# Moving the loads of the natural groups' stacks from SP to ACT, and reading row numbers for four sorted groups at once, in a graph-network kernel

## The chip, the cores and the metric

The kernel runs on 1 core of one Trainium2 chip. The metric is the device time of one execution in microseconds (us). The engines are PE (TensorE; PEld is its weight load), DVE (VectorE), ACT (ScalarE), POOL (GpSimd) and SP (SyncE, which here only issues DMAs). A "q" behind a name (SPq, ACTq) is that engine's own instruction queue, with register work, waits and DMA issues.

## The reference

There are 6250 nodes with 128 features, and 200000 edges with 16 features, sorted by destination. Three message-passing layers run one after the other, then an attention layer over the same edges; each of the two parts ends in a residual and a layer norm.

```python
for l in range(W1.shape[0]):                       # 3 layers
    msg_in = jnp.concatenate([x[src], edge_attr], axis=1)
    h = jax.nn.relu(msg_in @ W1[l] + b1[l]) @ W2[l] + b2[l]
    aggr = jax.ops.segment_sum(h, dst, num_segments=n) / denom
    x = x @ Wself[l] + bself[l] + aggr
...
x = _layernorm(x + _L0_gnn_ref(x, ...))
x = _layernorm(x + _L1_gnn_ref(x, ...))            # attention by edges
```

## The kernel before, in words

The edges are cut into 392 groups of 512 edges (4 tiles of 128). 224 groups are **sorted** ("S"): setup sorts their edges by source inside 14 domains of destinations, so that the rows of x for one tile come from one contiguous block of 128 rows, which a one-hot matmul picks apart. 168 groups are **natural** ("N"): they keep their order, and POOL gathers their rows with four indirect DMAs (L1162), one for each tile. For both kinds the term of the edge attributes is a matmul of a **stack** (three bf16 parts of the attributes, transposed) with the weights.

`message_pass(layer)` is run for layers 0, 1 and 2; the text calls them passes 0, 1 and 2. Pass 0 builds the stacks and one-hots and stores them in DRAM: `n_stream` for natural groups (128 KB each) and `s_stream` for sorted ones (328 KB). Passes 1 and 2 only load them again, into three slots `stkN` and four slots `streamS`. All three have one loop of 14 turns (one for each domain), and a turn has 28 units in the fixed order `PATTERN = "NSNSNSSNSNSNSS" * 2`: 12 N and 16 S. Each engine runs its own program over the same units, with fixed distances: at step u

- SP issues the four window loads `maxB<-x_parts` of unit u+8 if it is S (L1112), after a read of its four row numbers from `block_row` into registers (L1108) with a check of them (L1109), and then the load of the stored stack of unit u+6: `work<-s_stream` (L1140) or `work<-n_stream` (L1143).
- POOL gathers the rows of unit u if it is N (L1162), as soon as ACT has copied its indices (L1178).
- PE computes the terms of unit u+2 (L1294 and L1296 for S, L1281 for N), which wait for the stack and the windows, and sums unit u-2 into its destinations (L1324 for S, L1311 for N).
- DVE adds PE's term to the gathered rows of unit u+1 (L1357), splits messages into bf16 parts (L1379, L1370), and adds sums to `acc` (L1391, L1399).
- ACT makes the first bf16 part of unit u+1 (L1213), the second of unit u (L1218), and copies the indices of unit u+10 if it is N (L1178), once the message of the N unit six N units earlier, which had the same slot, has been made.

`hold` (L289 to L292) is a wait on a semaphore. SP holds a window load until PE has made the terms of the S unit four S units earlier (`s_terms_made`), an `s_stream` load until that unit's sums are made (`sums_made`), and an `n_stream` load until the terms of the N unit three N units earlier are made (`n_terms_made`). Each engine takes its own program strictly in order. `all_steps` (L1061 to L1074) writes the loop: some steps ahead, 13 turns of a hardware loop, whose end is a branch back (L1064), and the last turn. Each pass ends in a barrier of all engines, since the node update that follows needs the whole sum.

Of the kernel before, what the change touches and what calls it, by code (L numbers as in the profile page):

```python
# [15 lines left out]
N_NODES, N_EDGES, D, DE, N_LAYERS = 6250, 200000, 128, 16, 3  # L16
TILES = 4
# [18 lines left out]
S_GROUPS = S_EDGES // GROUP  # L36
# [9 lines left out]
LEAD = 32  # L46
# [17 lines left out]
def gnn_attention(nc, x, src, dst, edge_attr, W1, b1, W2, b2, Wself, bself, Wq, bq, Wk, bk, Wv, bv, out):  # L64
    ctx = ExitStack()
    with ctx:
        def sb(name, shape, dt=fp32):
            return ctx.enter_context(nc.sbuf_tensor(name, shape, dt))
# [4 lines left out]
        def sem(name):  # L73
            return ctx.enter_context(nc.semaphore(name))
# [17 lines left out]
        n_stream = nc.dram_tensor("n_stream", (N_GROUPS, P, GROUP), bf16, kind="Internal").ap()  # L92
# [16 lines left out]
        block_row = sb("block_row", [1, S_GROUPS * TILES], i32)  # L109
# [49 lines left out]
        stkN = work[:, :].bitcast(bf16)[:, stkN_at:stkN_at + 3 * GROUP].rearrange("p (s j f) -> p s j f", s=3, j=TILES)  # L159
# [129 lines left out]
        def hold(engine, semaphore, value):  # L289

            engine.wait_ge(semaphore, value)
            engine.sem_inc(s_tick, 1)  # L292
# [497 lines left out]
        n_stream_moved = [sem(f"n_stream_moved{n}") for n in range(3)]  # L790
# [9 lines left out]
        n_terms_made = sem("n_terms_made")  # L800
# [260 lines left out]
        def all_steps(engine, step, ahead, behind, begin=None):  # L1061
            for u in range(-ahead, behind):
                step(0, u)
            with engine.Fori(0, DOMAINS - 1) as it:  # L1064
                if begin is not None:
                    begin(it)
                for u in range(behind, UNITS + behind):
                    step(it, u)
            if begin is not None:
                begin(DOMAINS - 1)  # L1070
            for u in range(behind, UNITS + behind):
                step(DOMAINS - 1, u)
# [6 lines left out]
        def message_pass(layer):  # L1079
            first_layer = layer == 0  # L1080
            N0, S0, U0 = layer * N_GROUPS, layer * S_GROUPS, layer * TOTAL
# [10 lines left out]
            with nc.Block() as block:  # L1092
                @block.sync
                def _(sp):
                    def store_stream(v):
                        if v.is_s():
                            hold(sp, place_onehot_made, v.k + 1)
                            hold(sp, stack_copied, v.at + 1)
                            sp.dma_start(s_stream[bass.ds(v.k, 1), :, :].rearrange("a p w -> (a p) w"), streamS[:, v.slot, :]).then_inc(s_stream_moved[v.slot], 16)
                        elif v.is_n():  # L1100
                            hold(sp, stack_copied, v.at + 1)
                            sp.dma_start(n_stream[bass.ds(v.k, 1), :, :].rearrange("a p w -> (a p) w"),
                                         stkN[:, v.place % 3, :, :].rearrange("p j f -> p (j f)")).then_inc(n_stream_moved[v.place % 3], 16)

                    rows = [nc.sync.alloc_register(f"row{layer}_{j}") for j in range(TILES)]

                    def load_windows(v):
                        nc.sync.load(rows, block_row[0:1, bass.ds(v.k * TILES, TILES)])  # L1108
                        firsts = [nc.sync.snap(r, min_val=0, max_val=N_NODES - 1) for r in rows]  # L1109
                        hold(sp, s_terms_made, LEAD + S0 + v.k - 3)  # L1110
                        for j in range(TILES):
                            sp.dma_start(window[:, v.slot, j, :, :].rearrange("p k f -> p (k f)"), x_parts[bass.ds(firsts[j], P), :]).then_inc(s_windows_in[v.slot], 16)  # L1112

                    def load_first(v):
                        if v.is_s():
                            hold(sp, source_onehot_made, LEAD + v.k - 1)
                            lane, half = v.it * (S_PER // 2) + v.place // 2, v.place % 2
                            sp.dma_start(srel[:, v.bank, :], srel_rows[bass.ds(lane, 1), half * GROUP:(half + 1) * GROUP].to_broadcast([P, GROUP])).then_inc(s_sources_in[v.bank], 16)
                            load_windows(v)
                        elif v.is_n():  # L1120
                            hold(sp, stack_rows_made, LEAD + v.earlier(N_SLOTS) + 1)
                            edges = GROUP
                            start = (v.k + S_GROUPS) * GROUP
                            if isinstance(v.k, int) and v.k >= N_GROUPS - 2:
                                edges = (REST, GROUP)[v.k - (N_GROUPS - 2)]
                                start = (start, N_EDGES - GROUP)[v.k - (N_GROUPS - 2)]
                            sp.dma_start(attr[0:edges // TILES, v.slot, :], edge_attr[bass.ds(start, edges), :].rearrange("(p j) k -> p (j k)", j=TILES)).then_inc(n_attributes_in[v.slot], 16)

                    def step_first(it, u):
                        load_first(Unit(it, u + 5))  # L1130
                        store_stream(Unit(it, u))

                    def load_later(it, u):
                        v = Unit(it, u + 8)
                        if v.is_s():
                            load_windows(v)
                        v = Unit(it, u + 6)
                        if v.is_s():
                            hold(sp, sums_made, LEAD + U0 + v.earlier(4) + 1)
                            sp.dma_start(streamS[:, v.slot, :], s_stream[bass.ds(v.k, 1), :, :].rearrange("a p w -> (a p) w")).then_inc(s_stream_moved[v.slot], 16)  # L1140
                        elif v.is_n():
                            hold(sp, n_terms_made, LEAD + N0 + v.k - 2)
                            sp.dma_start(stkN[:, v.place % 3, :, :].rearrange("p j f -> p (j f)"),  # L1143
                                         n_stream[bass.ds(v.k, 1), :, :].rearrange("a p w -> (a p) w")).then_inc(n_stream_moved[v.place % 3], 16)

                    if first_layer:
                        all_steps(sp, step_first, 5, 1)
                        for s in range(4):
                            sp.wait_ge(s_stream_moved[s], (S_GROUPS // 4 + 1) * 16)
                        for s in range(3):  # L1150
                            sp.wait_ge(n_stream_moved[s], (N_GROUPS // 3 + 1) * 16)
                    else:
                        all_steps(sp, load_later, 8, 1)

                @block.gpsimd
                def _(pool):
# [18 lines left out]
                def _(act):  # L1175
# [4 lines left out]
                    def copy_s_index(v):  # L1180
                        hold(act, stack_rows_made, LEAD + v.earlier(4) + 1)
                        nc.scalar.activation(idxS[v.slot][:, :], eidxT[:, bass.ds(v.k, 1), :].rearrange("p a j -> p (a j)"), ACT.Copy).then_inc(s_index_copied, 1)

                    def copy_index(it, u):
                        v = Unit(it, u + 10)
                        if v.is_n():
                            copy_n_index(v)
                        v = Unit(it, u + 6)
                        if v.is_s() and first_layer:
                            copy_s_index(v)  # L1190

                    def stack_part(v, k):
                        rows = srow[:, v.u % 2, :, 3 * k * DE:3 * (k + 1) * DE].rearrange("p j (m f) -> p j m f", m=3)
# [38 lines left out]
                    def step(it, u):  # L1232
                        v = Unit(it, u + 2)
                        if v.on and first_layer:
                            stack_copy(v)
                        v = Unit(it, u + 1)
                        if v.on:
                            first_part(v)
                        ahead = Unit(it, u + 3)
                        if ahead.on and first_layer:  # L1240
                            stack_part(ahead, 0)
                        v = Unit(it, u)
                        if v.on:
                            second_part(v)
                        if ahead.on and first_layer:
                            stack_part(ahead, 1)
                        copy_index(it, u)

                    for u in range(0, 6):
                        if Unit(0, u).is_s() and first_layer:  # L1250
                            copy_s_index(Unit(0, u))
# [3 lines left out]
                    for u in range(-3, 0):  # L1255
                        v = Unit(0, u + 2)
# [867 lines left out]
```

## Time and profile before

| | |
|---|---|
| median of 3 runs | 6792.2 us (6791.8 to 6795.73) |
| the profiled execution's own time | 6793.06 us |
| its span | 6791.4 us |
| busy share of the span | PE 70%, PEld 57%, DVE 60%, ACT 40%, POOL 68% |
| pass 0 | about 318 to 2410 us |
| passes 1 and 2 | about 2537 to 3507 us and 3608 to 4579 us |

The shares are means over stages with different limits. Of SP no busy time is counted, since it only issues DMAs: what it does is seen in its timeline and in its waits. The two passes that the change touches most fill 1941 us of the span.

### The profile page before, as it was taken

How to read it: one execution, taken by the hardware profiler on the slowest of the kernel's cores; microseconds unless marked ns; L12 is line 12 of the kernel's file. 1: busy time of each engine (PE TensorE's matmuls, PEld its weight loads, DVE VectorE, ACT ScalarE, POOL GpSimd, SP SyncE). 2: the span in 40 equal slices, each digit the busy share in tenths (PEclk: the TensorE clock that was granted, in tenths of full speed). 3: DMA queues.
4: the chain of work that ended last, by engine and by line, in shares of the span. 5: the costliest groups of instructions: out<-in, count | busy, mean ns of one | idle time of the engine just before them, and what ended most of it. 6: DMA issues, size and time to landing. Idle time of an engine off the chain costs nothing. (4 is left out here: it accounts for less than half of the span.)

```text
span 6791.4 us, 178129 instructions
## 1 busy us (share of the span) xinstructions
PE 4740.1 (70%) x50910; PEld 3853.4 (57%) x50911; DVE 4105.5 (60%) x11937; ACT 2745.0 (40%) x7334; POOL 4647.4 (68%) x4681
## 2 busy tenths in 40 slices
PE   2056666566666647777775777775999998999996
PEld 2044444444444425555554555553778777777775
DVE  4655655555565566666664666666555555555556
ACT  2044444444444424444443444442333333333333
POOL 3177777777777747777756777762777777777773
PEclk6577777777777769999987999997555555555555
DMA  5145545455554428888866888873444444444444
GB/s 177 34 130 132 137 130 136 131 132 132 137 136 132 131 79 240 242 237 244 236 175 199 242 238 241 238 224 101 130 130 130 130 130 130 130 130 130 130 130 109
DMA packets 856092, 1066.83 MB, mean 157 GB/s; under 512 B 168056, under 2 KB 681639, under 8 KB 854648
## 3 DMA queue, kind: packets, MB, share of 16 engines
q1 hardware_dynamic: 677820, 637.62, 31.2%
q0 software_dynamic: 174032, 421.85, 24.4%
q8 instruction: 173, 2.83, 0.2%
q14 instruction: 375, 3.07, 0.1%
q10 hardware_dynamic: 3692, 1.45, 0.1%
HBM read 911.62 MB, written 145.98 MB: 156 GB/s over the span
## 5 line engine op out<-in xcount | busy, mean ns | idle before, releaser
L1162 POOL DMA_INDIRECT work<-gather_rows,idx x2016 | 2074.6, 1029 | 746.2 <-issue 576.8
L1724 POOL DMA_INDIRECT work<-kv_rows,idx x1568 | 1497.7, 955 | 515.1 <-issue 452.6
L1167 POOL DMA_INDIRECT extg<-ext_rows,idxS x896 | 889.8, 993 | 290.2 <-issue 271.1
L1798 PE MATMUL psB<-nodeT,shared 128*128 x3136 | 707.9, 388 | 38.3 <-ACT shared L1739 28.4
L1798 PEld LDWEIGHTS psB<-nodeT,shared 128*128 128x128 f32 x3136 | 659.7, 311 | 129.8 <-issue 127.9
L1324 PE MATMUL psG<-work,shared 128*128 128x272 fp8e4 x4032 | 637.7, 318 | 0.0
L1324 PE MATMUL psG<-work,maxB 128*128 128x272 fp8e4 x4032 | 627.1, 315 | 1.2 <-DVE maxB L1370 1.2
L1294 PE MATMUL psC<-wst,work 128*128 128x128 bf16 x1344 | 320.3, 238 | 390.6 <-DMA work<-s_stream 177.6
L1294 PE MATMUL psD<-wst,work 128*128 128x128 bf16 x1344 | 308.0, 229 | 379.1 <-DMA work<-s_stream 167.8
L1324 PEld LDWEIGHTS psG<-work,shared 128*128 128x128 bf16 x4032 | 439.4, 111 | 125.9
L1324 PEld LDWEIGHTS psG<-work,maxB 128*128 128x128 bf16 x4032 | 434.8, 110 | 125.2 <-issue 1.4
L1230 ACT ACTIVATE work<-psH 128x512 bf16<-128x512 bf16 x392 | 234.0, 597 | 599.3 <-PE psH L1271 568.5
L1218 ACT ACTIVATE shared<-work 128x512 bf16<-128x512 f32 x588 | 366.0, 622 | 236.8 <-DVE work L1379 235.4
L1218 ACT ACTIVATE maxB<-work 128x512 bf16<-128x512 f32 x588 | 366.3, 623 | 230.0 <-DVE work L1379 228.1
L1735 ACT ACTIVATE shared<-psA 128x256 f32<-128x256 f32 x392 | 150.1, 383 | 674.2 <-PE psA L1791 674.2
L1370 DVE TENSOR_TENSOR maxB<-work,maxB 128x512 bf16<-128x512 f32 x588 | 401.6, 683 | 0.3
L1370 DVE TENSOR_TENSOR shared<-work,shared 128x512 bf16<-128x512 f32 x588 | 401.4, 683 | 0.0
L1271 PE MATMUL psH<-ident_h,srow 128*128 128x128 bf16 x1568 | 189.3, 257 | 303.4 <-DVE srow L1419 303.1
L1296 PE MATMUL psC<-maxB,work 128*128 128x128 bf16 x4032 | 399.8, 241 | 0.0
L1294 PEld LDWEIGHTS psC<-wst,work 128*128 128x128 bf16 x1344 | 143.0, 106 | 450.8 <-issue 450.4
L1294 PEld LDWEIGHTS psD<-wst,work 128*128 128x128 bf16 x1344 | 137.0, 102 | 456.9 <-issue 456.0
L1409 DVE TENSOR_SCALAR work<-iotaD,extg 128x272 fp8e4<-128x272 f16 x896 | 288.5, 383 | 170.1 <-DMA extg<-ext_rows,idxS 169.5
(307 smaller groups left out, 11101.4 us busy)
## 6 DMA issues: line engine op xcount, KB each, us to landing
maxB<-x_parts SPq DMA_DIRECT2D x2688, 96.0 KB
work<-s_stream SPq DMA_DIRECT2D x448, 328.0 KB
s_stream<-work SPq DMA_DIRECT2D x224, 328.0 KB
work<-n_stream SPq DMA_DIRECT2D x336, 128.0 KB
work<-gather_rows,idx POOLq DMA_INDIRECT x2016
work<-srel_rows SPq DMA_DIRECT2D x224, 128.0 KB
work<-kv_rows,idx POOLq DMA_INDIRECT x1568
n_stream<-work SPq DMA_DIRECT2D x168, 128.0 KB
```

What stands on the lines that cost most here:

```text
L1162: nc.gpsimd.indirect_dma_start(msg[:, v.slot, j, :], None, gather_rows[0:N_NODES, :], bass.IndirectOffsetOnAxis(ap=idx[v.slot][:, j:j + 1] ...
L1167: nc.gpsimd.indirect_dma_start(extg[:, v.slot, j, :], None, ext_rows[:, :], bass.IndirectOffsetOnAxis(ap=idxS[v.slot][:, j:j + 1], axis=0) ...
L1218: nc.scalar.activation(parts_of(v)[:, 1, :, :], rest, ACT.Copy).then_inc(message_part1, 1)
L1230: nc.scalar.activation(out_rows, psH[:, 0:GROUP // 2].bitcast(bf16).rearrange("p (j f) -> p j f", j=TILES), ACT.Copy).then_inc(stack_copie ...
L1271: last = nc.tensor.transpose(psH[:, 0:GROUP // 2].bitcast(bf16)[:, j * P:(j + 1) * P], srow[:, v.u % 2, j, :], ident_h[:, :])
L1294: nc.tensor.matmul(total, stkS[:, v.slot, j, :], wst[:, layer, :], start=True, stop=False)
L1296: last = nc.tensor.matmul(total, ohs[:, v.slot, j, :], window[:, v.slot, j, k, :], start=False, stop=(k == 2))
L1324: last = nc.tensor.matmul(psG[:, 0:DWIN], whole[:, k, j, :], ohd[:, v.slot, j, :], start=(begins and k + j == 0), stop=(ends and k == 2 an ...
L1370: nc.vector.tensor_tensor(part(v, 2), rest_of(v), part(v, 1), ALU.subtract).then_inc(message_parts, 1)
L1409: last = nc.vector.tensor_scalar(ohd[:, v.slot, j, :], iotaD[:, :], extg[:, v.slot, j, DE:EXT], None, ALU.is_equal, saturate=False)
L1724: nc.gpsimd.indirect_dma_start(kv[:, u, j, :], None, kv_rows[0:N_NODES, :], bass.IndirectOffsetOnAxis(ap=idx[u][:, j:j + 1], axis=0)).then ...
L1798: last = nc.tensor.matmul(psB[:, j * WIN:(j + 1) * WIN], keysT[:, j * P:(j + 1) * P], nodeT[:, bass.ds(base, WIN)], start=True, stop=True)
```

## The change

In passes 1 and 2 SP no longer issues the loads of `n_stream`; ACT does, as the last thing of its step u, for unit u+6 as SP did, behind the same hold. For the first six units it issues them before anything else of the pass. In all passes SP reads row numbers for four sorted groups (16 registers) with one register load, and takes four of them for each group; the list is emptied where a turn of the loop begins, so that each turn makes four such loads for its 16 S units.

```diff
-                    rows = [nc.sync.alloc_register(f"row{layer}_{j}") for j in range(TILES)]
+                    rows = [nc.sync.alloc_register(f"row{layer}_{j}") for j in range(4 * TILES)]
+                    first_rows = []
+
+                    def forget_rows(it):
+                        first_rows.clear()
 
                     def load_windows(v):
-                        nc.sync.load(rows, block_row[0:1, bass.ds(v.k * TILES, TILES)])
-                        firsts = [nc.sync.snap(r, min_val=0, max_val=N_NODES - 1) for r in rows]
+                        if not first_rows:
+                            groups = min(4, S_GROUPS - v.k) if isinstance(v.k, int) else 4
+                            nc.sync.load(rows[0:groups * TILES], block_row[0:1, bass.ds(v.k * TILES, groups * TILES)])
+                            first_rows[:] = [nc.sync.snap(r, min_val=0, max_val=N_NODES - 1) for r in rows[0:groups * TILES]]
+                        firsts = [first_rows.pop(0) for _ in range(TILES)]
                         hold(sp, s_terms_made, LEAD + S0 + v.k - 3)
...
-                        elif v.is_n():
-                            hold(sp, n_terms_made, LEAD + N0 + v.k - 2)
-                            sp.dma_start(stkN[:, v.place % 3, :, :].rearrange("p j f -> p (j f)"),
-                                         n_stream[bass.ds(v.k, 1), :, :].rearrange("a p w -> (a p) w")).then_inc(n_stream_moved[v.place % 3], 16)
...
-                        all_steps(sp, step_first, 5, 1)
+                        all_steps(sp, step_first, 5, 1, forget_rows)
...
-                        all_steps(sp, load_later, 8, 1)
+                        all_steps(sp, load_later, 8, 1, forget_rows)
...
+                    def load_n_stack(v):
+                        if v.is_n() and not first_layer:
+                            hold(act, n_terms_made, LEAD + N0 + v.k - 2)
+                            act.dma_start(stkN[:, v.place % 3, :, :].rearrange("p j f -> p (j f)"),
+                                         n_stream[bass.ds(v.k, 1), :, :].rearrange("a p w -> (a p) w")).then_inc(n_stream_moved[v.place % 3], 16)
...
                         copy_index(it, u)
-
+                        load_n_stack(Unit(it, u + 6))
+
+                    for u in range(0, 6):
+                        load_n_stack(Unit(0, u))
```

SP's instructions inside the loop of passes 1 and 2, before, from the last window load of an S unit to the first of the next (an "ISA" row is register work, often with a wait; `block_row` is the table of row numbers in SBUF):

```order
L1112 DMA maxB<-x_parts 128x384
L291 ISA
L1140 ISA [waits sums_made]
L1140 DMA work<-s_stream 128x1312
L291 REGISTER_ALU
L1143 ISA [waits n_terms_made]
L1143 DMA work<-n_stream 128x512
L1108 ISA
L1108 TENSOR_LOAD block_row
L1109 ISA
L1112 ISA [waits s_terms_made]
L1112 DMA maxB<-x_parts 128x384
```

The same place in the changed kernel (L1119 is the window load, L1147 the load of `s_stream`):

```order
L1119 DMA maxB<-x_parts 128x384
L291 ISA
L1147 ISA [waits sums_made]
L1147 DMA work<-s_stream 128x1312
L291 REGISTER_ALU
L1119 ISA [waits s_terms_made]
L1119 DMA maxB<-x_parts 128x384
```

The load of `n_stream` with its wait has gone, and so has the register load with its check. Four times a turn the register load stands there still, as at the head of the loop, with two check instructions in place of one:

```order
L1064 ISA
L1114 TENSOR_LOAD block_row
L1115 ISA x2
L1119 ISA [waits s_terms_made]
L1119 DMA maxB<-x_parts 128x384
```

ACT's instructions inside the same loop, before, from the second part of one unit over the copy of indices to the first part of the next unit but one:

```order
L1218 ACTIVATE shared<-work 128x512 [waits message_rest]
L291 REGISTER_ALU
L1178 ISA [waits message_parts]
L1178 ACTIVATE idx<-srcT 128x4
L291 REGISTER_ALU
L1211 ISA [waits sums_made]
L1213 ACTIVATE maxB<-psD 128x512 [waits s_terms_made]
```

And in the changed kernel (L1227, L1181, L1220 and L1222 are the same work; L1198 is the moved load):

```order
L1227 ACTIVATE shared<-work 128x512 [waits message_rest]
L291 REGISTER_ALU
L1181 ISA [waits message_parts]
L1181 ACTIVATE idx<-srcT 128x4
L291 REGISTER_ALU
L1198 ISA [waits n_terms_made]
L1198 DMA work<-n_stream 128x512
L291 REGISTER_ALU
L1220 ISA [waits sums_made]
L1222 ACTIVATE maxB<-psD 128x512 [waits s_terms_made]
```

Three instructions more stand ahead of the first part. Before the loop ACT's pass begins with three issues of L1198, ahead of the first five copies of indices.

## Rows read from the trace of the kernel before

**Rows 1.** Windows of passes 0 and 1: PE, PEld, DVE, ACT, POOL busy us, clock, DMA share, GB/s.
```profile
318.00:2410.00 2092.00, 1280.68 (x12096) 980.01 (x12096) 1232.01 (x3220) 919.77 (x2346) 1577.24 (x1568) 0.74 0.50 132
2537.00:3507.00 970.00, 682.22 (x8960) 563.29 (x8960) 663.97 (x1302) 459.19 (x948) 690.82 (x672) 0.96 0.82 237
```

**Rows 2.** Waits of SP (us in total, times, longest), 2700 to 3300 us.
```profile
SPq L292 <- PE psG L1324: 7.0, 7, 1.7
```

**Rows 3.** Timeline of SP in pass 1: start us, us, issues.
```profile
3204.70 1.88 SPq L1112 DMA_DIRECT2D maxB<-x_parts  x4
3206.91 0.33 SPq L1140 DMA_DIRECT2D work<-s_stream  x1
3207.59 0.33 SPq L1143 DMA_DIRECT2D work<-n_stream  x1
3208.77 1.94 SPq L1112 DMA_DIRECT2D maxB<-x_parts  x4
...
3213.23 1.89 SPq L1112 DMA_DIRECT2D maxB<-x_parts  x4
3215.45 0.33 SPq L1140 DMA_DIRECT2D work<-s_stream  x1
3216.62 1.88 SPq L1112 DMA_DIRECT2D maxB<-x_parts  x4
```

**Rows 4.** Timeline of SP across the end of one loop turn.
```profile
2622.48 0.33 SPq L1140 DMA_DIRECT2D work<-s_stream  x1
2626.80 0.34 SPq L1143 DMA_DIRECT2D work<-n_stream  x1
```

**Rows 5.** Waits of PE, 2700 to 3300 us.
```profile
PE psD L1294 <- DMA work<-s_stream: 54.2, 50, 2.5
...
PE psC L1294 <- DMA work<-s_stream: 53.2, 34, 3.5
```

**Rows 6.** Groups of POOL in message passes 0, 1 and 2 (busy, mean ns, idle before).
```profile
L1167 POOL DMA_INDIRECT extg<-ext_rows,idxS x896 | 889.8, 993 | 290.2 <-issue 271.1 <-ACT idxS L1182 19.1
...
L1162 POOL DMA_INDIRECT work<-gather_rows,idx x672 | 690.8, 1028 | 260.6 <-issue 187.4 <-ACT idx L1178 73.3
...
L1162 POOL DMA_INDIRECT work<-gather_rows,idx x672 | 696.3, 1036 | 257.4 <-issue 189.4 <-ACT idx L1178 68.0
```

**Rows 7.** Waits of POOL for ACT in passes 1 and 2.
```profile
POOL work L1162 <- ACT idx L1178: 73.3, 69, 5.0
...
POOL work L1162 <- ACT idx L1178: 68.0, 64, 5.0
```

**Rows 8.** Timeline: last gather and last sum of passes 1 and 2.
```profile
3482.91 0.95 POOL L1162 DMA_INDIRECT work<-gather_rows,idx  x1 [0.30 <-issue]
...
3505.38 0.44 DVE L1399 TENSOR_TENSOR acc<-acc,psG 128x272 f32 x1 [2.34 <-PE psG L1324]
...
4556.68 0.95 POOL L1162 DMA_INDIRECT work<-gather_rows,idx  x1 [0.30 <-issue]
...
4577.90 0.44 DVE L1399 TENSOR_TENSOR acc<-acc,psG 128x272 f32 x1 [2.34 <-PE psG L1324]
```

**Rows 9.** Register loads: ns min/median/max; 4 on SP, 12 on DVE, and DVE's checks.
```profile
L1108 SPq TENSOR_LOAD <-block_row x672: 294/299/569, 318.0 to 4559.2; - x168
...
L1349 DVEq TENSOR_LOAD <-base_row x42: 846/851/1454, 354.1 to 4518.0; - x42
...
L1351 DVEq FUSED_REGOPS  x84: 101/214/239, 356.2 to 4519.5; - x84
```

**Rows 10.** Two DMA issues of ACT, after message pass 2.
```profile
L1641 ACTq DMA_DIRECT2D srow<-in_L_gnn_Wv x1: 448/448/448, 4579.2 to 4579.2; - x1
...
L1642 ACTq DMA_DIRECT2D srow<-in_L_gnn_bk x1: 925/925/925, 4579.7 to 4579.7; - x1
```

**Rows 11.** DMA rate in 40 slices of 2700 to 3300 us.
```profile
GB/s 249 249 256 256 203 221 257 254 221 228 246 251 262 206 249 254 251 234 217 247 254 259 211 224 258 251 252 207 242 255 257 204 239 255 248 261 198 232 245 263
```

**Rows 12.** Longest waits of PE in message pass 0.
```profile
PE psH L1271 <- DVE srow L1419: 303.1, 194, 10.4
```

## The prediction

> **What bounds the kernel now.** I went from the busy windows of each pass to the waits of SP, since SP issues what moves, then to PE's and POOL's waits, and last to the timeline for the price of each issue.
>
> In pass 1 no engine is full: of 970 us PE is busy 682, POOL 691, DVE 664, ACT 459 [rows 1]. SP, for which no busy time is counted, hardly waits: 7.0 us in the 600 us from 2700 to 3300 [rows 2]. Its timeline shows issue after issue at fixed distances [rows 3], and the others wait for what it issues: PE 107.4 us of the same 600 for `s_stream` [rows 5]. POOL waits too, though not for SP: it waits for the copy of indices, which ACT makes when it comes to that step, so that POOL is held to the pace of the whole [rows 7]. SP's issue time is the pace of passes 1 and 2. Pass 0 is another matter: POOL makes 1568 gathers [rows 1] one after the other, with the ordinary gap of 0.30 us, and waits for indices only 19.1 us over 896 of them [rows 6]; POOL paces it, and nothing that the change does there reaches POOL.
>
> SP's time for a turn of 16 S and 12 N: an S unit without an `n_stream` load takes 3216.62 - 3213.23 = 3.39 us; one with it 3208.77 - 3204.70 = 4.07 us, so an `n_stream` load costs 0.68 [rows 3]. At the end of a turn SP does nothing for 2626.80 - 2622.81 = 3.99 us where 0.35 is usual, 3.6 us extra [rows 4]. That makes 16 x 3.39 + 12 x 0.68 + 3.6 = 66.0 us; the pass gives 970 / 14 = 69.3 with its ends, its waits and a few long issues.
>
> **The change part by part.**
>
> *The `n_stream` loads leave SP:* 12 x 0.68 = 8.2 us of a turn.
>
> *The register loads.* Between the end of an `n_stream` issue and the next window issue lie 3208.77 - 3207.92 = 0.85 us, between the windows and `s_stream`, where no register load stands, 3206.91 - 3206.58 = 0.33 [rows 3]: a load and its check cost 0.52, and 16 of them 8.3 us. No row has a load of 16 registers. Lower bound: 12 on DVE take 0.851. Upper bound: four loads of 0.299, 1.2 us. From 4 and 12 registers each further one costs (0.851 - 0.299) / 8 = 0.07, so I take 1.13 us, with two checks of about 0.25 (DVE's, 0.214 for some 7 registers) and 0.15 of gaps [rows 9]: 1.8 us, four times a turn 7.2. This half saves only 1.1 us of a turn; with the bounds, 0.8 to 2.2. The Trainium skill, "Runtime: NRT & Kernel Launch", section "Instruction fetch mechanics", gives about 200 ns for each register even in bulk; the rows have 70 ns, so the trace does not agree, and by the page 16 registers would take 3.2 us (an estimate) and this half would cost SP some 7 us of a turn instead of saving 1. SP would then still be 1 us ahead of before.
>
> *SP after:* 69 - 8.2 - 1.1 is about 59 to 60 us a turn. It is no longer the last.
>
> *What is late next: POOL.* A turn has 48 gathers of 1.028 (pass 1) or 1.036 us (pass 2), each with a gap of 0.305, which POOL's row [rows 8] has as 0.30 and pass 0's 290.2 / 896 as 0.32 [rows 6]: 64.2 us. So of SP's 9.3 us only some 5 can be had. DVE at 664 / 14 = 47.4 and PE at 48.7 us a turn are further away [rows 1]. Taken over the passes: POOL's waits for indices are 73.3 us in 69 and 68.0 in 64 [rows 7]; less the ordinary 0.305 each that leaves 52.3 + 48.5 = 100.8 us, the most that POOL can give up. From that come off:
> - what remains of such waits: in pass 0, where POOL paces, 19.1 us [rows 6], of which some 4 are ordinary gaps, so about 15 us in 2092; for two passes 13 us.
> - gathers are longer where the other engines are busy: 1.03 us here against 0.993 in pass 0 [rows 6]. Denser work by 5% adds about 5 us over both passes.
> - each pass now begins with three loads on ACT ahead of the first indices. ACT's issues took 0.448, or 0.925 in the worst [rows 10]; with 0.35 of wait and register work, 3 x 0.8 = 2.4 us, for both passes 5.
>
> The ends of the passes give something back. Now POOL ends its last gather at 3483.86 and the last sum is done at 3505.82, 22.0 us later; in pass 2 20.7 us [rows 8]. POOL is that far ahead because SP holds the rest back. Once POOL paces, what follows it is the landing, the units 26 and 27, and a drain of three steps: five steps of 2.3 us and 2 us, 13.5. That saves 8.5 + 7.2 = 15.7 us.
>
> *What ACT pays.* 12 issues of 0.8 us (bounds 0.8 to 1.3) are 10 to 15 us a turn on an engine that is busy 459 / 14 = 33 us of 69 [rows 1]. I cost them at nothing: what hides them is ACT's idle time, half the turn. Behind a waiting issue stands the first part of the next unit but one, for which DVE and then PE wait. But the hold is for the terms of an N unit that ended before unit u+1's, which ACT has just used; it should not wait. The loads come no later than now, since SP, now the last of all, issues them late.
>
> **Sum:** 100.8 - 13 - 5 - 5 + 15.7 = 93.5 us off the profiled 6793.1, 6699.6; its median lies 0.9 lower, so **6699 us**.
>
> **Can the transfers keep up?** The 16 DMA engines are busy 82% at 237 GB/s [rows 1]; at the new pace they must move 237 x 970 / 922 = 249. In the slices without a stall they already move 249 to 263 [rows 11]. So I take it that they can, with little to spare.
>
> **The rivals.**
>
> *Half of it (13%).* Something between 64 and 69 us a turn appears: transfers that land later at 249 GB/s, or steps in which ACT's extra issue comes just ahead of a part that DVE needs. For it: the DMA share, and PE, ACT and DVE wait for each other all the time. Against: the stretches between the stalls of SP run at 66 us a turn already. At half the gain 6792 - 46 = 6746.
>
> *No change (5%).* PE waits for the landing of `s_stream`, not for SP: if the transfer and not its issue is late, ACT's help moves nothing. The Trainium skill, "DMA: Bandwidth & Descriptors", section "Issuing engines are not separate DMA queues", says so: all issuers share the same 16 DMA engines, and a second issuer saves only the time to issue, usually small beside the transfer. Against it here: SP's own queue is the one that never rests [rows 2, 3]. Time 6792.
>
> *Slower: ACT becomes the pace (4%).* A turn leaves ACT 69.3 - 32.8 = 36.5 us. From (36.5 / 12) = 3.0 us for one load, a wait at its hold included, ACT is later than SP was. Only a wait does that, since the longest issue here is 0.925 [rows 10]. At 3.3 us a load, 28 turns x 12 x 0.3 = 101 us more: 6893.
>
> *Slower: PE's clock (3%).* Where POOL paces, in pass 0, PE's granted clock is 0.74, in pass 1 0.96 [rows 1]. PE is busy 682 us there and idle 288; of these 174 are waits for `s_stream`, at the rate of [rows 5], and end. If the other 114 stay, PE needs more than 970 us from a clock of 0.96 x 682 / 856 = 0.76 down, if none of them stays from 0.68. At 0.70, with half of them, it is 935 + 57 = 992, for two passes 44 us more: 6836. Against: the low clock of pass 0 comes with waits of up to 10.4 us [rows 12], and such waits end here.
>
> **How the numbers follow.** The forecast has 75%; its own range is 6675 (no waits left, gathers as now, shorter ends) to 6730 (remaining waits at twice pass 0's rate, ends as now). Upwards the half gain belongs in the 80% as well: 6675 to 6760. A measurement of this kernel tells about 0.2%, 13.6 us. Faster: forecast and half, 88%. Within 0.2%: 5%. Slower: 7%.
>
> **What would show it.** SP's timeline: no `n_stream`, window starts of consecutive S units 2.9 us apart where SP isn't held, and waits at `s_terms_made` or `sums_made` that before were missing. POOL's waits for indices in passes 1 and 2 below 15 us together, the passes some 922 and 924 us long, the last gather about 13 us ahead of the last sum. PE's waits for `s_stream` gone, and DVE's L1357 waiting for gathered rows instead. A register load of about 1.1 us. I am wrong if POOL still waits for ACT's indices, if ACT's load takes over 1 us, or if SP still has no waits.

## The result, and the profile after

The changed kernel takes **6757.3 us** (median of 6 runs, 6754.9 to 6766.0) against 6797.7 us (6791.8 to 6802.6) for the kernel before: a ratio of 0.994, interval 0.993 to 0.996. It is faster, by 40 us and not by the 93.5 that the prediction worked out, at the high end of the range of 6675 to 6760.

Busy windows of passes 0, 1 and 2 of the changed kernel, with the columns of [rows 1]:

```profile
318.00:2410.00 2092.00, 1261.23 (x12096) 971.17 (x12096) 1231.53 (x3220) 920.92 (x2344) 1577.32 (x1568) 0.76 0.50 132
2537.00:3490.00 953.00, 675.64 (x8960) 577.70 (x8960) 659.28 (x1302) 458.88 (x952) 699.15 (x672) 0.94 0.81 242
3590.00:4540.00 950.00, 677.82 (x8960) 576.97 (x8960) 660.80 (x1302) 458.94 (x952) 696.94 (x672) 0.93 0.81 242
```

Pass 0 has not moved: its last sum ends at 2409 us in both traces. Pass 1 takes some 951 us instead of 970, a turn 68 us instead of 69.3; 922 was forecast. POOL still waits for ACT's copy of indices; its two groups, in passes 1 and 2, answer to [rows 6]:

```profile
L1165 POOL DMA_INDIRECT work<-gather_rows,idx x672 | 699.2, 1040 | 237.6 <-issue 189.2 <-ACT idx L1181 48.4
...
L1165 POOL DMA_INDIRECT work<-gather_rows,idx x672 | 696.9, 1037 | 230.9 <-issue 191.6 <-ACT idx L1181 39.3
```

There were 54 and 48 of these waits. Less the ordinary 0.305 us each, 87.7 us is 56.6 us of real waiting, where it was 100.8. SP's waits from 2700 to 3300 us, to be laid beside the 7.0 us of [rows 2]:

```profile
SPq L292 <- PE psG L1336: 83.2, 56, 4.0
```

and PE's over the same 600 us, beside [rows 5]:

```profile
PE psC L1306 <- DMA work<-s_stream: 81.2, 40, 5.9
...
PE psD L1306 <- DMA work<-s_stream: 37.8, 33, 1.7
```

The first of the two was foreseen, the second was not. SP now has time: it stands 83 us at `sums_made`, waiting for a free stream slot. Yet PE waits 119 us for `s_stream`, 12 more than before, and the longest single wait has gone from 3.5 to 5.9. SP's timeline at the end of one turn of its loop shows where a wait of this kind, one of 5.3 us, comes from:

```profile
2818.08 1.88 SPq L1119 DMA_DIRECT2D maxB<-x_parts  x4
2820.31 0.33 SPq L1147 DMA_DIRECT2D work<-s_stream  x1
2826.16 2.28 SPq L1119 DMA_DIRECT2D maxB<-x_parts  x4
2828.79 0.61 SPq L1147 DMA_DIRECT2D work<-s_stream  x1
```

and PE's timeline of the same moment (the first load of a unit's terms, in brackets what ended the idle time ahead of it):

```profile
2825.24 0.22 PE L1306 MATMUL psD<-wst,work 128*128 128x128 bf16 x1 [1.71 <-DMA work<-s_stream]
...
2833.58 0.27 PE L1306 MATMUL psC<-wst,work 128*128 128x128 bf16 x1 [5.29 <-DMA work<-s_stream]
```

Between 2820.64 and 2826.16 SP issues nothing for 5.5 us: the branch back, and then the first register load of the new turn. The `s_stream` load issued at 2828.79 is the one that PE waits for until 2833.58, 5.29 us long.

The ends of the passes, as in [rows 8]:

```profile
3467.82 0.95 POOL L1165 DMA_INDIRECT work<-gather_rows,idx  x1 [0.30 <-issue]
...
3488.30 0.44 DVE L1411 TENSOR_TENSOR acc<-acc,psG 128x272 f32 x1 [2.33 <-PE psG L1336]
...
4513.85 0.95 POOL L1165 DMA_INDIRECT work<-gather_rows,idx  x1 [0.31 <-issue]
...
4538.77 0.44 DVE L1411 TENSOR_TENSOR acc<-acc,psG 128x272 f32 x1 [2.33 <-PE psG L1336]
```

From the last gather's end to the last sum's end it is 20.0 and 24.4 us, not the 13.5 of the forecast: POOL does not set the pace yet. The register load, its two checks, and the load moved to ACT, by line (ns, least, median, most; compare [rows 9]):

```profile
L1114 SPq TENSOR_LOAD <-block_row x171: 310/975/994, 317.7 to 4509.0; - x171
...
L1115 SPq FUSED_REGOPS  x339: 38/158/188, 318.7 to 4510.0; - x170
...
L1198 ACTq DMA_DIRECT2D work<-n_stream x336: 334/344/882, 2536.0 to 4515.5; - x168
```

### The profile page after: what moved, and what is told of

It reads as the page before. It is cut to its first block and busy times, and to the rows that moved or that the text cites. A ratio compares the mean times of both kernels' runs of the same rounds, so it can differ in the third digit from the quotient of the medians.

```text
span 6753.2 us, 176998 instructions
## 1 busy us (share of the span) xinstructions
PE 4716.5 (70%) x50910; PEld 3877.6 (57%) x50911; DVE 4097.4 (61%) x11937; ACT 2745.3 (41%) x7334; POOL 4656.9 (69%) x4681
## 5 line engine op out<-in xcount | busy, mean ns | idle before, releaser
L1227 ACT ACTIVATE shared<-work 128x512 bf16<-128x512 f32 x588 | 366.5, 623 | 242.3 <-DVE work L1391 237.5
L1227 ACT ACTIVATE maxB<-work 128x512 bf16<-128x512 f32 x588 | 366.8, 624 | 231.0 <-DVE work L1391 227.1
```

Of the source, the lines that this page charges most:

```text
L1227: nc.scalar.activation(parts_of(v)[:, 1, :, :], rest, ACT.Copy).then_inc(message_part1, 1)
```

## The experiments

Medians of 4 to 11 runs each; the kernel before had 6796.6, 6794.2 and 6794.2 us in the three sets (experiments 1 to 4, 5 to 8, 9 to 12). The edits are shown against the kernel they start from. All kernels compute the whole output.

### 1. The move to ACT alone

```diff
 # changed kernel
-                    rows = [nc.sync.alloc_register(f"row{layer}_{j}") for j in range(4 * TILES)]
+                    rows = [nc.sync.alloc_register(f"row{layer}_{j}") for j in range(TILES)]
...
-                        if not first_rows:
...
-                        firsts = [first_rows.pop(0) for _ in range(TILES)]
+                        nc.sync.load(rows, block_row[0:1, bass.ds(v.k * TILES, TILES)])
+                        firsts = [nc.sync.snap(r, min_val=0, max_val=N_NODES - 1) for r in rows]
```

> The changed kernel with SP reading four row numbers for each sorted group again, so only the move of the n_stream loads to ACT is left. Theory 1 (the stream slots: an s_stream load waits for the sum of the sorted group four before, so sum, issue, landing and terms form a loop that paces between SP's stalls): SP needs about 1.5 us a turn more than in the changed kernel, most of it inside waits; 6757 to 6775. Theory 2 (SP's issue time is still the whole pace): SP's turn is 2.5 us longer than in the changed kernel, 28 turns: 6825. Theory 3 (ACT's new issues cost what SP's time gives back): about 6757.

Measured: **6687.7 us**, 0.984 (0.983 to 0.985), below all three theories. Half of the change is worth more than the whole. Its window of pass 1, SP's waits from 2700 to 3300 us, and POOL's for indices in the same stretch:

```profile
2537.00:3460.00 923.00, 672.42 (x8961) 567.12 (x8962) 646.42 (x1306) 476.49 (x952) 691.65 (x673) 0.95 0.85 249
```
```profile
SPq L292 <- PE psG L1333: 77.4, 71, 3.9
```
```profile
POOL work L1162 <- ACT idx L1178: 8.2, 27, 0.3
```

POOL's 27 waits are 0.3 us each, the ordinary gap: POOL paces the pass, as forecast. From the end of the last gather (3436.42) to the end of the last sum (3452.07) it is 15.6 us. And SP passes the end of its loop turn almost without loss:

```profile
2813.56 0.33 SPq L1144 DMA_DIRECT2D work<-s_stream  x1
2815.08 1.88 SPq L1116 DMA_DIRECT2D maxB<-x_parts  x4
```

From 2813.89 to 2815.08 are 1.2 us, of which 0.85 are the usual gap with a register load. A loop of 13 turns is branched back 12 times; at the thirteenth branch SP goes straight on, in 0.05 us. So passes 1 and 2 have 24 branches back (the expectations count 26). In the median over these 24, SP's gap from the branch to its next instruction is 0.2 us here and 3.7 in the changed kernel and in the kernel before; the 24 gaps add up to 5, 88 and 91 us. A long gap is called a stall from here on.

### 2. The register loads alone

```diff
 # kernel before: the edit of rows, load_windows and forget_rows as in the change,
 # with the n_stream loads left on SP
```

> The kernel before with only the register loads changed: SP reads 16 row numbers at once, and still issues the n_stream loads. The changed kernel's trace has 1.46 us for such a load with its checks, against 4 x 0.52 before, so SP gains 2.5 us a turn. If SP's issue time is the pace of the kernel before: 28 x 2.5 = 70 us at most, 6730 to 6760. Theory 1 (slots) caps it near the changed kernel: 6750 to 6770. Theory 3 (ACT's issues cost as much as they give): this one would be faster than the changed kernel, below 6745.

Measured: **6843.6 us**, 1.007 (1.005 to 1.008), 47 us slower than before. No theory had this. SP now stands at holds as well. SP's waits from 2700 to 3300 us, and two of PE's in the same stretch:

```profile
SPq L292 <- PE psG L1331: 47.1, 40, 3.1
```
```profile
PE psC L1301 <- DVE work L1386: 39.6, 25, 2.1
PE psD L1301 <- DVE work L1386: 25.6, 18, 2.0
```

PE waits 102 us for `s_stream`, about as before (107), but 65 us for DVE's split of messages (L1386), where it was 25. The branch gap is 3.5 us. So neither saved issue time nor held time tells the cost: the question became what a long piece of SP's time does when slots are few.

### 3. Eight stream slots instead of four

```diff
 # changed kernel, passes 1 and 2
-                            hold(sp, sums_made, LEAD + U0 + v.earlier(4) + 1)
-                            sp.dma_start(streamS[:, v.slot, :], ...).then_inc(s_stream_moved[v.slot], 16)
+                            hold(sp, sums_made, LEAD + U0 + v.earlier(8) + 1)
+                            sp.dma_start(eight[v.place % 8][0], ...).then_inc(s_reloaded[v.place % 8], 16)
```

> The changed kernel with eight slots for the stored streams of sorted groups in passes 1 and 2 instead of four, so that a load waits for the sum of the group eight before. Theory 1 (slots): SP's waits for sums_made go, it runs ahead and even its 3.6 us stall at the end of a turn is covered; POOL paces at about 64.5 us a turn and its waits for indices fall below 10 us a pass: 6695 to 6715. Theory 3 (ACT's issues) and theory 4 (the transfers land too late at this rate): no change, 6750 to 6765.

Measured: **6678.4 us**, 0.983 (0.982 to 0.984), 17 us below what theory 1 had, with the branch gap still 3.7 us. PE's longest sums of waits from 2700 to 3300 us no longer name the stream:

```profile
PE psD L1321 <- DVE work L1406: 42.7, 32, 2.6
PE psG L1351 <- DVE shared L1397: 28.7, 34, 2.6
...
PE psC L1321 <- DMA work<-s_stream: 5.5, 5, 1.5
```

The stall is all there and costs nothing, as experiment 8 will confirm: SP has run ahead before it comes.

### 4. Half the branches

```diff
 # changed kernel, passes 1 and 2
-                        all_steps(sp, load_later, 8, 1, forget_rows)
+                        for u in range(-8, 1):
+                            load_later(0, u)
+                        with sp.Fori(0, (DOMAINS - 2) // 2) as pair:
+                            forget_rows(None)
+                            for u in range(1, 2 * UNITS + 1):
+                                load_later(pair * 2, u)
+                        for d in range(DOMAINS - 2, DOMAINS):
...
```

> The changed kernel with SP's loop in passes 1 and 2 written for two domains a turn, so that the branch back with its 3.6 us comes 12 times instead of 26. Theory 1 with the stall uncovered (four slots don't let SP run ahead): each branch less gives most of its 3.6 us, 14 x 2 to 3.6 = 28 to 50 us less, 6707 to 6730. If the stall is covered and only the slots pace: 6750 to 6760.

Measured: **6697.3 us**, 0.986 (0.984 to 0.987), 10 us below the range. 10 stalls of 3.8 us (38 us in all) instead of 24 of 3.7 take 60 us off the changed kernel; 14 stalls are worth some 50. POOL's waits for indices from 2700 to 3300 us are at their ordinary gap again, though this stretch has four stalls and SP has four slots:

```profile
POOL work L1174 <- ACT idx L1190: 8.8, 29, 0.3
```

### 5. The changed kernel, its loops shifted

```diff
 # changed kernel
                         all_steps(sp, step_first, 5, 1, forget_rows)
+                        for _ in range(44):
+                            sp.sem_inc(s_tick, 1)
...
                         all_steps(sp, load_later, 8, 1, forget_rows)
+                        if layer == 1:
+                            for _ in range(38):
+                                sp.sem_inc(s_tick, 1)
```

`s_tick` is a semaphore that nobody waits for: 82 empty instructions that stand between SP's passes, outside its loops.

> The changed kernel, with 44 empty semaphore increments on SP at the end of pass 0 and 38 at the end of pass 1, where SP has nothing to do, so that SP's loops of passes 1 and 2 begin at the places of the program where those of e1_act_only begin, whose branch back took 0.2 us and not 3.6. Theory 5 (the stall at the branch hangs on where SP's loop lies in its program, and is what parts the changed kernel from e1_act_only): the stall goes, and 6685 to 6700. Theory 6 (the 16-register load, 1.5 us in one piece ahead of windows that SP must issue before the next stream, is what parts them): the stall may go, but 6735 to 6757 stays.

Measured: **6686.7 us**, 0.984 (0.983 to 0.986): 71 us faster than the changed kernel for 82 instructions that do nothing. Its branch gap is 0.2 us. Two issues around a turn's end, the branch and the long register load between them:

```profile
2812.44 0.33 SPq L1147 DMA_DIRECT2D work<-s_stream  x1
2814.90 1.88 SPq L1119 DMA_DIRECT2D maxB<-x_parts  x4
```

2.1 us instead of the 5.5 of the changed kernel, with the same loop. The same pair inside a turn, with the register load but no branch between, is 1.8 us apart:

```profile
2827.85 0.33 SPq L1147 DMA_DIRECT2D work<-s_stream  x1
2829.97 1.92 SPq L1119 DMA_DIRECT2D maxB<-x_parts  x4
```

The kernel equals experiment 1 within their ranges: where SP doesn't stall and POOL paces, the register half is worth nothing. It is also within 11 us of experiment 4, which still has ten stalls: those ten cost 1 us each, while the 24 of the changed kernel cost 71 us, 3.0 each.

### 6. The move to ACT alone, its loops shifted into the stall

The edit of experiment 5 on the kernel of experiment 1, with 212 and 218 empty instructions.

> The mirror image: e1_act_only (the move to ACT alone) with 212 and 218 empty increments at the same two places, so that its loops begin where, counted modulo 256 instructions, those of the changed kernel do. Theory 5: the branch takes 3.6 us again and the time goes to 6735 to 6760. Theory 6: the time stays at 6685 to 6700 whatever the branch takes. If both count, something between for this kernel and for e5_after_shifted.

Measured: **6778.4 us**, 0.998 (0.997 to 0.999), 18 us above the range of theory 5, with a branch gap of 3.7 us. The timeline answers to that of experiment 1:

```profile
2829.98 0.33 SPq L1144 DMA_DIRECT2D work<-s_stream  x1
2834.88 2.27 SPq L1116 DMA_DIRECT2D maxB<-x_parts  x4
```

4.6 us instead of 1.2. The kernel is 90.7 us slower than that of experiment 1. Part of that are the empty instructions themselves, since there are enough of them here to outlast the pass. The last sum of pass 0 and of pass 1, each with SP's first issue of what follows:

```profile
2411.88 0.43 DVE L1413 TENSOR_TENSOR acc<-acc,psG 128x272 f32 x1
2417.66 0.35 SPq L936 DMA_DIRECT2D w<-in_L_gnn_W  x1
...
3496.27 0.44 DVE L1413 TENSOR_TENSOR acc<-acc,psG 128x272 f32 x1 [2.33 <-PE psG L1338]
...
3500.26 0.33 SPq L936 DMA_DIRECT2D w<-in_L_gnn_W  x1
```

From sum to issue it is 5.35 and 3.55 us, where experiment 1 has 0.45 both times: 8 us more. That leaves some 83 us, and the 24 branch gaps hold 89.0 - 5.2 = 84 us more. With four slots and a stall in every turn, the stall is paid whole here.

### 7. Half the branches in the kernel before

The edit of experiment 4 on the kernel before.

> The kernel before with SP's loop in passes 1 and 2 written for two domains a turn: 14 branches fewer of 3.7 us and nothing else. SP's issue time was taken for the whole pace of the kernel before; then all of it comes back: 14 x 3.7 = 52 us, 6735 to 6750. If the slots or another loop share in the pace: 6760 to 6780.

Measured: **6730.9 us**, 0.991 (0.989 to 0.992), below the range again. 63 us, where 14 stalls of 3.7 make 52. That is a fifth more than they hold themselves; where the rest comes from I haven't separated.

### 8. The move to ACT alone, with eight slots

The edit of experiment 3 on the kernel of experiment 1.

> e1_act_only with the eight stream slots of e3_eight_slots. Both had POOL without any wait for indices in passes 1 and 2, so POOL paces both and the slots should add nothing: 6675 to 6690. Lower than 6665 would mean that POOL was not yet the last.

Measured: **6678.2 us**, 0.984 (0.982 to 0.986), the same as with the register half (experiment 3).

### 9 and 10. Eight slots with the register loads alone, and with the kernel before

The edit of experiment 3 on the kernel of experiment 2, and on the kernel before.

> e2_reg_only (four row-number reads in one, n_stream still on SP; it was 47 us slower than the kernel before) with eight stream slots. If its loss is that SP, now here and there ahead, is held by the four slots and then falls behind by its 1.5 us loads, the slots free it and its shorter program counts: 28 x 2.5 = 70 us less than the kernel before less what the slots cost nothing, 6720 to 6740. If the loss lies elsewhere (the long load itself delays windows or transfers): 6800 to 6845 stays.

> The kernel before with eight stream slots and nothing else. There SP hardly waited (7 us in 600), so more slots can't help: 6785 to 6797. Below 6770 would mean that the slots held it too, and that SP's issue time alone was not its pace.

Measured: **6700.4 us**, 0.986 (0.985 to 0.988), and **6764.6 us**, 0.996 (0.994 to 0.997). With slots enough, the edit that alone cost 47 us gives 64 us. That is 2.3 us a turn, and the loads' own time says 2.5 (below). Experiment 9 lies 20 us below its range and experiment 10 20 us below its own. In experiment 10 no wait of SP is left from 2700 to 3300 us, so it is SP's bare issue time that paces it; that the kernel before gains 30 us from slots says that its 20 waits in pass 1, of up to 3 us, had cost it something too. By the mark that was set ahead, 6770, SP's issue time alone was not the pace of the kernel before.

### 11 and 12. Can the two kernels that stall be shifted out of it?

The edit of experiment 5 on the kernel of experiment 2 (38 and 210 empty instructions) and on the kernel before (250 and 172).

> e2_reg_only with 38 and 210 empty increments, so that SP's loops of 378 instructions begin (pass 1) and begin (pass 2) where those of e1_act_only do. If a loop of this size can lie free of the stall, the branch takes 0.2 us and the time falls by 26 x 3.4 = 88 us or more, to 6700 to 6760. If its length brings the stall in any place: 6835 to 6850, with 3.5 us at each branch.

> The kernel before with 250 and 172 empty increments, its loops of 398 instructions beginning at the same places modulo 256. If the stall goes: 26 x 3.6 = 94 us less, some 6700 (POOL paces then), without any of the change. If a loop of 398 stalls in any place: 6790 to 6805, the increments at the end of pass 0 costing up to 8 us.

Measured: **6839.1 us**, 1.007 (1.005 to 1.008), and **6808.1 us**, 1.002 (1.001 to 1.003). The second is 3 us above its range. Both still stall, 3.6 and 3.8 us a turn. The timeline of experiment 12 at the end of a turn, 4.5 us between the two issues where [rows 4] has 4.0:

```profile
2623.41 0.33 SPq L1140 DMA_DIRECT2D work<-s_stream  x1
2628.28 0.34 SPq L1143 DMA_DIRECT2D work<-n_stream  x1
```

### What the twelve make together

| slots, branch gap | neither half | registers | ACT | both |
|---|---|---|---|---|
| four, 3.5 to 3.8 us | 6794 | 6844 | 6778 (6770 without the increments' 8 us) | 6757 |
| four, 0.2 us | not reached | not reached | 6688 | 6687 |
| eight, 3.6 to 3.8 us | 6765 | 6700 | (6678, gap 0.2) | 6678 |

What the branch gap is, the DMA queues show. These are the queues of the changed kernel from 2700 to 3300 us (packets, MB, share), and then those of experiment 1:

```profile
q1 hardware_dynamic: 102979, 104.32, 57.1%
q0 software_dynamic: 13885, 28.45, 17.6%
q10 hardware_dynamic: 15540, 14.16, 7.3%
q14 instruction: 45, 0.37, 0.2%
```
```profile
q1 hardware_dynamic: 108038, 109.51, 59.7%
q0 software_dynamic: 14368, 29.45, 19.1%
q10 hardware_dynamic: 16128, 14.69, 7.7%
```

The changed kernel fetches instructions in these nine turns, five packets a turn; experiment 1 fetches none. The same goes for all the others: 41 to 46 packets where SP's gap is 3.5 to 3.8 us at each turn (the kernel before, experiments 2, 3, 6, 9, 10, 11, 12), 31 and 35 in experiments 4 and 7 with half the branches, none in experiments 5 and 8, where the gap is 0.2. In the changed kernel the packets also lie where the stall is: after each of the nine branches one starts 1.6 to 2.4 us later, while SP stands still, and SP goes on 3.1 to 4.2 us after the branch. The Trainium skill, "Runtime: NRT & Kernel Launch", section "Instruction fetch mechanics", says that a taken branch whose target isn't among the two pages of instructions at hand has to fetch it first. By that rule the gap is the fetch, and whether a loop pays it depends on where its ends fall. The packets and experiments 5 and 6 agree with it.

## Why the prediction was right, and where it wasn't

**SP's issue time as the pace of passes 1 and 2: right with slots enough, only in part with four.** In experiment 10 SP never waits, and 2.5 us less of SP's time a turn gives 2.3 us less of the pass (experiment 9). With the four slots that the prediction dealt with, it isn't the whole pace: more slots alone take 30 us off the kernel before, and 2.5 us less of SP's time a turn makes it 47 us slower (experiment 2).

**"What is late next: POOL": the step that failed.** The sum set POOL's 64.2 us a turn against SP's 59 to 60, as means over a turn. (Its 59 to 60 came from the pass's 69; from its own count of 66.0 it would have been 56.7.) SP's own time was in fact even less: 16 x (3.39 - 0.52) + 4 x 1.46 + 3.6 = 55.4 us. But a mean pays a stall of 3.6 us from slack only if SP can be far enough ahead when the stall comes, and with four slots it isn't. From the code: the S unit four S units earlier is always 7 units earlier, so at step u SP may load `s_stream` of unit u+6 when unit u-1 has been summed, the last thing of PE's step u+1, and PE needs it first thing in step u+4. That leaves two steps, 2 x 68/28 = 4.9 us. In the timeline the load issued at 2820.31 is waited for until 2825.24, 4.9 us; the one of 2828.79 until 2833.58, 4.8 us. So a load that SP issues the moment its slot comes free lands when PE wants it, and everything by which SP is later than that, PE waits. In passes 1 and 2 there are 24 stalls. Taking them away gives 71 us in the changed kernel (experiment 5) and 83 in that of experiment 6, where the gaps themselves shrink by 83 and 84. The prediction counted the 3.6 us in SP's 66.0 but never asked how far ahead SP could be. This view of the slots rests on the code and two loads; that slots are what exposes the stall is shown, by experiments 3 and 8. It isn't complete either: with a stall in every second turn (experiment 4) four slots were nearly enough, 1 us a stall. The engines seem to make up one stall in two turns but not in one; that is inferred from the times, and no run shows what sets how fast they do.

**The sum where its condition holds: nearly right.** Experiment 1 has what was forecast for the whole change: 6688 against 6699. That its loop falls where SP doesn't stall is luck, not something that was forecast. Its terms: POOL's real waits of 100.8 us gone, with little or nothing of the 13 us that I left standing (27 ordinary gaps in 600 us); gathers of 691.65 / 673 = 1.028 us, so the 5 us for denser work didn't come; the end of pass 1 is 15.6 us, 6.4 saved and not 8.5. For the changed kernel itself POOL's real waits give 100.8 - 56.6 = 44.2 us. Counted by its rows, POOL's idle time with all ordinary gaps falls by 518.0 - 468.5 = 49.5 us over both passes, its gathers take 8.4 + 0.6 = 9.0 us longer (5 were forecast), and the ends 1.7 us (20.0 + 24.4 against 22.0 + 20.7): 38.8 us. The two profiled executions are 38.2 apart.

**"This half saves only 1.1 us of a turn": mis-sized.** The load of 16 took 0.975 us, not 1.13, and a check 0.158, not 0.25. With its gaps one takes 1.46 us: inside a turn, with no branch between, `s_stream` and window issue lie 1.79 us apart (2828.18 to 2829.97 in experiment 5), and 0.33 of that is the usual gap. Against four times 0.52 that saves some 0.6 us, 2.5 a turn. The load took 0.06 us a register. By the 200 ns of the Trainium skill, "Runtime: NRT & Kernel Launch", section "Instruction fetch mechanics", it would be 3.2 us, an estimate; the trace doesn't agree, and the measurement decides. That the half is a saving also hung on the condition above: one piece of 1.5 us four times a turn instead of 0.52 sixteen times costs 47 us with four slots and SP as the pace, gives 64 with eight, 13 to 21 with four slots, the stall and the ACT half (6770 or 6778 to 6757), and nothing where POOL paces. So that it came out as a saving in the changed kernel is not what the prediction's sum of SP's time explains.

**ACT's cost at nothing: right.** Its load takes 0.344 us, and pass 1 of experiment 1 runs at POOL's pace with it.

**The transfers keep up: right.** Pass 1 of experiment 1 moves the 249 GB/s that were worked out, at 0.85 of the DMA engines. The Trainium skill, "DMA: Bandwidth & Descriptors", section "Issuing engines are not separate DMA queues", says that all issuers' transfers run on the same engines and that a second one saves only the time to issue, usually small. The traces agree as far as they go: the engines' share rises with the bytes, 0.82 at 237 GB/s and 0.85 at 249. What the second issuer saves with the stall in place is 16 us (experiment 6), or 24 without the increments, and 22 with eight slots (6700 to 6678, experiments 9 and 3). The 106 us of experiment 1 hold the stall as well.

**The rivals.** "Half of it" came by its number (6746; 6757 measured), not by its mechanism: at 249 GB/s and with ACT's issues POOL paces (experiments 1 and 5), so neither landing nor ACT's steps are what remains. "ACT becomes the pace" and "PE's clock" did not come: the granted clock is 0.94 and 0.93 in passes 1 and 2. The rival that was missing is SP's own stall at a slot hold. What the text asked for as proof against it was there at once: POOL still waits for ACT's indices, and PE's waits for `s_stream` have not gone.

**Which half did what.** With the stall in place, as the changed kernel has it, ACT's half brings 16 us and the register half 21 more, or 24 and 13 if the increments' 8 us are taken out of experiment 6. Where SP doesn't stall, the kernel with ACT's half alone is 83 to 91 us faster still. How much of that the kernel before would gain by itself is not known, since it was not brought out of its stall.

## What to carry to other kernels

Before you spend an engine's mean slack, look at its longest single piece (a branch, a bulk load) and at how far its buffers let it run ahead when that piece comes: if that is less than the piece, most of it can be paid, however idle the engine is on average (71 of 83 us and 83 of 84 here), unless the next one comes late enough (experiment 4). When an in-order issuer with a hardware loop is near the critical path, read its gap at the branch and the instruction queue's packets for every version that you compare, since an edit that only changes a program's length can move them by more than the edit itself is worth. Here the cure that holds is the move to ACT with eight stream slots, 6678 us (0.983) whether the loop stalls or not (experiments 3 and 8); slots without the move give 6765. The move alone gets 6688 us, but only by where its loop falls.

## What the runs showed of the hardware

- In passes 1 and 2 SP's taken branch costs 0.2 us or, in the median, 3.5 to 3.8 us (3.1 to 4.5 one by one). The same loop of 318 executed instructions has either, by its place (experiment 5 against the changed kernel), and so has one of 338 (1 and 6); loops of 378 and 398 stalled at both places tried, and those of 635 and 794 (experiments 4 and 7) at their one. In pass 0, whose loop has 533 or 554, it costs 2.4 to 3.7 us in every kernel.
- With it go five packets a turn on the instruction queue (7 and 8 in the double turns of experiments 4 and 7), or none.
- A register load of 16 took 0.975 us where four took 0.299 [rows 9].
- 250 empty semaphore increments on SP took 15 us in experiment 12, 0.06 each. They ran past the last sum: SP's next issue came 7.7 us after it in pass 0 and 1.3 in pass 1, instead of 0.45 in the kernel before. So they are some 8 us of the 14 by which experiment 12 is slower; the rest is within what a measurement can tell.

Open is the rule by which a place stalls: two places were tried for each of the loops of 318 to 398 instructions, and none brought the kernel before out of it. Open too is how the 47 us of experiment 2 come about in detail: the runs show that slots remove it, and that its SP waits at holds 47 us in 600, no more.
